# Recurrent block, local attention: inverse lengths as exp(-0.5 ln x) on ScalarE, queries scaled before the keys' parts are added on GpSimd

## The edit

In the attention, VectorE now raises the summed squares to at least 1e-24, directly after the sums, and ScalarE takes Ln of them and Exp with a factor of -0.5; before, ScalarE took Sqrt and VectorE the maximum with 1e-12 and the reciprocal, behind the shift of the scores. The layer norms in the layers do the same with their variance. A call names the table of ScalarE that has both functions, ahead of the layers, ahead of the last norm group in the net, and ahead of the next layer. On GpSimd the queries' scaling comes before the adding of the keys' parts. The renaming of semaphores and their counts is left out of the diff.

```diff
--- before.py
+++ after.py
@@ -46,6 +46,8 @@
 DI = int(C * 4 * 2 / 3)
 DCH = [(o, min(P, DI - o)) for o in range(0, DI, P)]
 QK_SCALE = 8.0
+LEAST_SQUARE = 1e-24
+LOG_AND_EXP = "natural_log_exp_and_others"
 FIRST_SEM = 150
@@ -1592,9 +1594,11 @@
                         reach(act, l, net_summed, 0)
                     nc.scalar.activation(square[:, 1], by_head(KEY_SLOT), ACT.Square).then_inc(k_squared, 1)
-                def roots(t):
-                    reach(act, l, summed, 2 * t + 2)
-                    nc.scalar.activation(root[:, t % 2], length[:, t % 2], ACT.Sqrt).then_inc(rooted, 1)
+                def invert(t):
+                    reach(act, l, guarded, t + 1)
+                    nc.scalar.activation(root[:, t % 2], length[:, t % 2], ACT.Ln).then_inc(logged, 1)
+                    reach(act, l, logged, t + 1)
+                    nc.scalar.activation(inverse[:, t % 2], root[:, t % 2], ACT.Exp, scale=-0.5).then_inc(inverted, 1)
                 def out_q(t):
                     reach(act, l, q_turned, t + 1)
@@ -1640,9 +1644,11 @@
                     nc.scalar.activation(squares[:, c % 2, :], centred[:, four(c), :].rearrange("p t n -> p (t n)"),
                                          ACT.Square).then_inc(squared, 1)
-                def norm_roots(g):
+                def norm_invert(g):
                     reach(act, l, norm_evened, g + 1)
-                    nc.scalar.activation(norm_root[:, cells(g)], norm_total[:, cells(g)], ACT.Sqrt).then_inc(norm_rooted, 1)
+                    nc.scalar.activation(norm_root[:, cells(g)], norm_total[:, cells(g)], ACT.Ln).then_inc(norm_logged, 1)
+                    reach(act, l, norm_logged, g + 1)
+                    nc.scalar.activation(norm_root[:, cells(g)], norm_root[:, cells(g)], ACT.Exp, scale=-0.5).then_inc(norm_inverted, 1)
                 def norm_out(c):
                     reach(act, l, backs, c + 1)
@@ -1656,19 +1662,20 @@
                         reach(act, l, added, t + 1)
                         low(t // 4, False)
-                def first_roots():
+                def first_invert():
                     square_of(1)
-                    norm_roots(0)
+                    norm_invert(0)
                 def square_next_q(t):
                     if t or not l:
                         square_q(t)
+                nc.scalar.preload_act_table_set(LOG_AND_EXP)
                 for l in range(LAYERS):
-                    steps((square_next_q, 0), (square_k, 0), (out_q, 1), (out_k, 1), (out_p, 2), (last(first_roots), 2), (roots, 0),
+                    steps((square_next_q, 0), (square_k, 0), (out_q, 1), (out_k, 1), (out_p, 2), (last(first_invert), 2), (invert, 0),
                           (out_v, 0), (raise_p, 1), (last(lambda: square_of(0)), 1), (out_o, 2), (shift_low, 4))
                     square_of(2)
-                    norm_roots(1)
+                    norm_invert(1)
                     reach(act, l, added, NT)
                     low(NCH - 1, False)
                     reach(act, l, fetched, 16 * FETCHES)
@@ -1683,12 +1690,14 @@
                         if 1 <= u and u + LATE - 1 < NCH:
                             square_of(u + LATE - 1)
                         if u == NCH - LATE + 1:
-                            norm_roots(2)
+                            nc.scalar.preload_act_table_set(LOG_AND_EXP)
+                            norm_invert(2)
                         if f == 1 and c + 1 < NCH:
                             norm_out(c + 1)
                         if f == 2 and c and l + 1 < LAYERS:
                             low(c - 1, True)
                     if l + 1 < LAYERS:
+                        nc.scalar.preload_act_table_set(LOG_AND_EXP)
                         l += 1
                         square_q(0)
                         l -= 1
@@ -1739,11 +1748,9 @@
                                             top[:, :].rearrange("p (h n) -> p h n", h=2).unsqueeze(3)
                                             .to_broadcast([P, 2, PAIRS, DH]), ALU.subtract).then_inc(shifted, 1)
-                def invert(t):
-                    reach(dve, l, rooted, t + 1)
-                    nc.vector.tensor_scalar(root[:, t % 2], root[:, t % 2], 1e-12, None, ALU.max).then_inc(guarded, 1)
-                    reach(dve, l, guarded, t + 1)
-                    nc.vector.reciprocal(inverse[:, t % 2], root[:, t % 2]).then_inc(inverted, 1)
+                def guard(t):
+                    reach(dve, l, summed, 2 * t + 2)
+                    nc.vector.tensor_scalar(length[:, t % 2], length[:, t % 2], LEAST_SQUARE, None, ALU.max).then_inc(guarded, 1)
                 def totals(t):
                     reach(dve, l, raised, t + 1)
@@ -1782,10 +1789,6 @@
                     nc.vector.tensor_scalar(norm_total[:, cells(g)], norm_total[:, cells(g)], 1.0 / C, EPS, ALU.mult,
                                             ALU.add).then_inc(norm_evened, 1)
-                def norm_invert(g):
-                    reach(dve, l, norm_rooted, g + 1)
-                    nc.vector.reciprocal(norm_root[:, cells(g)], norm_root[:, cells(g)]).then_inc(norm_inverted, 1)
-
                 def finish(c):
                     reach(dve, l, net_summed, NCHUNKS * (c + 1))
                     reach(dve, l, lows, c + 1)
@@ -1806,14 +1809,12 @@
                 def third_centre():
                     centre(2)
                     spread_of(1)
-                    norm_invert(0)
                     spread_of(2)
                     norm_even(1)
                 for l in range(LAYERS):
-                    steps((rotate_q, 0), (lengths, 0), (rotate_k, 0), (maxima, 1), (shift, 1), (last(first_centre), 1),
-                          (invert, 0), (add, 3), (totals, 1), (even, 1), (last(second_centre), 1), (last(third_centre), 2))
-                    norm_invert(1)
+                    steps((rotate_q, 0), (lengths, 0), (guard, 0), (rotate_k, 0), (maxima, 1), (shift, 1), (last(first_centre), 1),
+                          (add, 3), (totals, 1), (even, 1), (last(second_centre), 1), (last(third_centre), 2))
                     reach(dve, l, fetched, 16 * FETCHES)
                     for u, (c, f) in enumerate(units):
                         m = DCH[f][1]
@@ -1830,8 +1831,6 @@
                             centre(u + LATE)
                         if u == NCH - LATE:
                             norm_even(2)
-                        if u == NCH - LATE + 1:
-                            norm_invert(2)
                         if f == 1 and c:
                             finish(c - 1)
                     finish(NCH - 1)
@@ -1874,8 +1873,8 @@
                         reach(pool, l, ups, t // 4 + 1)
                 for l in range(LAYERS):
-                    steps((shift_up, 4), (lambda t: rotate(t, 0, q_parts, q_rotated), 0), (lambda t: rotate(t, 1, k_parts, k_rotated), 0),
-                          (lambda t: scale(t, 0, q_rotated, q_scaled), 0), (lambda t: scale(t, 1, k_rotated, k_scaled), 0))
+                    steps((shift_up, 4), (lambda t: rotate(t, 0, q_parts, q_rotated), 0), (lambda t: scale(t, 0, q_rotated, q_scaled), 0),
+                          (lambda t: rotate(t, 1, k_parts, k_rotated), 0), (lambda t: scale(t, 1, k_rotated, k_scaled), 0))
                     reach(pool, l, k_scaled, NT)
                     norm_scale(0)
                     reach(pool, l, norm_scaled, 1)
```

More of the change, by code:

```diff
@@ L1298, in layers @@
         p_turned, weighed, projected = st.sem("p_turned"), st.sem("weighed"), st.sem("projected")
-        q_squared, k_squared, rooted = st.sem("q_squared"), st.sem("k_squared"), st.sem("rooted")
+        q_squared, k_squared, logged = st.sem("q_squared"), st.sem("k_squared"), st.sem("logged")
         q_out, k_out, raised = st.sem("q_out"), st.sem("k_out"), st.sem("raised")
@@ L1319, in layers @@
         lows, ups, turned, summed_up, centres = (st.sem(n) for n in ("lows", "ups", "turned", "summed_up", "centres"))
-        squared, spread, norm_evened, norm_rooted, norm_inverted = (st.sem(n) for n in ("squared", "spread", "norm_evened", "norm_rooted", "norm_inverted"))
+        squared, spread, norm_evened, norm_logged, norm_inverted = (st.sem(n) for n in ("squared", "spread", "norm_evened", "norm_logged", "norm_inverted"))
         norm_scaled, backs, outs = (st.sem(n) for n in ("norm_scaled", "backs", "outs"))
@@ L1340, in layers @@
                 (k_turned, NT), (scored, NT), (p_turned, NT), (weighed, NT), (projected, NT), (q_squared, NT), (k_squared, NT),
-                (rooted, NT), (q_out, NT), (k_out, NT), (raised, NT), (p_out, NT), (o_out, NT), (v_out, NT), (q_parts, 2 * NT),
+                (logged, NT), (q_out, NT), (k_out, NT), (raised, NT), (p_out, NT), (o_out, NT), (v_out, NT), (q_parts, 2 * NT),
                 (k_parts, 2 * NT), (summed, 2 * NT), (guarded, NT), (inverted, NT), (topped, NT), (shifted, NT), (totalled, NT),
@@ L1344, in layers @@
```

(2 more changed lines are left out.)

## What the kernel has to compute

```python
def l2norm(t):
    return t / jnp.maximum(jnp.linalg.norm(t, axis=-1, keepdims=True), 1e-12)
...
def attn_layer(x, Wqkv, qs, ksc, Wo):          # 16 heads of 64, windows of 32
    q, k, v = jnp.split(x @ Wqkv, 3, -1)
    ...
    q = l2norm(q) * qs
    k = l2norm(k) * ksc
    q = q * cos * scale + rotate_half(q) * sin * scale
    k = k * cos * inv + rotate_half(k) * sin * inv
    out = local_attention(q, k, v)             # softmax over this window and the one before
    return out.transpose(0, 2, 1, 3).reshape(b, n, INNER) @ Wo

def ffn_layer(x, g, bln, W1, b1, W2, b2):
    mu = x.mean(-1, keepdims=True)
    var = ((x - mu) ** 2).mean(-1, keepdims=True)
    xn = (x - mu) / jnp.sqrt(var + 1e-05) * g + bln
    a, gate = jnp.split(xn @ W1 + b1, 2, -1)
    return a * jax.nn.gelu(gate, approximate=False) @ W2 + b2

for i in range(6):
    x = attn_layer(shift_tokens(x), ...) + x
    x = ffn_layer(shift_tokens(x), ...) + x
```

## Where the time went without the edit

| | |
|---|---|
| median of 3 runs | 5277.96 us (5277.02 to 5278.68) |
| the profiled execution: span | 5278.8 us |
| PE busy | 4696.7 us (89%) |
| DVE busy | 3759.8 us (71%) |
| ACT busy | 3210.9 us (61%) |
| POOL busy | 2077.7 us (39%) |
| L1847 POOL, adding of the parts, half a side, x768 | 1273 ns each |
| L1854 POOL, scaling of a side, x384 | 1903 ns each |
| L1593 ACT, squares of the keys, x192 | 1026 ns each |
| L1744 DVE, maximum with 1e-12, 32 numbers a token, between 3000 and 3200 us | 171 ns each |

### One profiled run, no edit

How to read it: one execution, slowest core, us unless ns; L and a number is a source line. 1 busy time by engine, 2 the same in 40 slices (tenths; PEclk the granted TensorE clock), 3 DMA queues, 4 the chain that set the end, 5 groups by cost and what they waited for, 6 DMA issues and landing times. The chain is left out here.

```text
span 5278.8 us, 167945 instructions
## 1 busy us (share of the span) xinstructions
PE 4696.7 (89%) x74448; PEld 2832.1 (54%) x74640; DVE 3759.8 (71%) x4672; ACT 3210.9 (61%) x3953; POOL 2077.7 (39%) x1499
## 2 busy tenths in 40 slices
PE   7868997997899699998998999989999999899998
PEld 5623334443333266655666466656665566646664
DVE  5668882334788488867887688858886788768885
ACT  5537673223677467765776577756776577657764
POOL 4330000002000156644665366635664566536651
PEclk9979997998999899999999999999999999999999
DMA  0021110002011111111111111111111111111110
GB/s 22 12 67 39 40 37 32 0 0 68 24 44 42 50 38 37 37 46 34 39 38 38 39 39 37 37 41 38 38 37 45 34 39 38 43 33 39 36 37 25
DMA packets 95780, 192.85 MB, mean 37 GB/s; under 512 B 27088, under 2 KB 45520, under 8 KB 93264
## 3 DMA queue, kind: packets, MB, share of 16 engines
q1 hardware_dynamic: 95056, 182.09, 13.4%
HBM read 60.36 MB, written 15.73 MB: 14 GB/s over the span
## 5 line engine op out<-in xcount | busy, mean ns | idle before, releaser
L1847 POOL TENSOR_TENSOR part_of_layer<-part_of_layer,sine_of_layer 128x512 f32<-128x512 f32 x768 | 960.7, 1273 | 964.6 <-DVE sine_of_layer L1709 964.6
L1854 POOL TENSOR_TENSOR part_of_layer<-part_of_layer,inverse_of_layer 128x1024 f32<-128x1024 f32 x384 | 722.5, 1903 | 142.0 <-DVE inverse_of_layer L1746 142.0
L965 ACT ACTIVATE prob_of_ca<-ps 128x1024 f32<-128x1024 f32 (+3 forms) x768 | 594.0, 814 | 261.8 <-PE ps L839 196.3
L1751 DVE TENSOR_REDUCE total_of_layer<-prob_of_layer 128x16 f32<-128x1024 f32 x192 | 234.2, 1220 | 414.8 <-ACT prob_of_layer L1621 414.8
L1706 DVE TENSOR_TENSOR part_of_layer<-ps,rope 128x1024 f32<-128x1024 f32 x384 | 466.1, 1214 | 10.0 <-ACT square_of_layer L1587 10.0
L1709 DVE TENSOR_TENSOR sine_of_layer<-ps,rope 128x1024 f32<-128x1024 f32 x384 | 465.6, 1212 | 0.0
L1427 PE MATMUL ps<-qkv,shifted 128*128 128x512 f32 x768 | 382.9, 621 | 82.9 <-ACT heads_out_of_layer L1617 69.4
L857 PE MATMUL ps<-keys_of_ca,queries_of_ca 64*128 64x512 bf16 (+3 forms) x1536 | 331.1, 342 | 130.1 <-DVE top_of_ca L997 60.8
L1505 PEld LDWEIGHTS ps<-prob_t_of_layer,mixed_of_layer 64*64 64x64 f32 x12288 | 336.8, 134 | 160.0 <-issue 150.9
L1414 PE MATMUL ps<-qkv,shifted 128*128 128x512 f32 x768 | 384.6, 623 | 27.7 <-POOL values_of_layer L1857 20.3
L1516 PE MATMUL ps<-heads_out_of_layer,wo 128*128 128x128 f32 x3072 | 386.1, 280 | 13.3 <-ACT heads_out_of_layer L1617 13.0
(11 more groups left out here) (206 smaller groups left out, 9882.0 us busy)
## 6 DMA issues: line engine op xcount, KB each, us to landing
mixed_of_layer<-values_of_layer SPq DMA_DIRECT2D x636, 128.0 KB
mixed_of_layer<-values_of_layer SPq DMA_DIRECT2D x264, 64.0 KB
queries_of_ca<-q_parts SPq DMA_DIRECT2D x384, 32.0 KB
keys_of_ca<-k_parts SPq DMA_DIRECT2D x384, 32.0 KB
qkv<-in_qkv SPq DMA_DIRECT2D x6, 1536.0 KB, 6.6
q_parts<-parts_of_ci SPq DMA_DIRECT2D x16, 384.0 KB, 2.6
k_parts<-parts_of_ci SPq DMA_DIRECT2D x16, 384.0 KB, 2.6
rope<-in_rope SPq DMA_DIRECT2D x6, 1024.0 KB, 9.1
```

The lines of the kernel that those rows point to most:

```text
L965: nc.scalar.activation(prob[:, i % 2, 2 * two:2 * two + 2, j:], ps[:, 2 * two:2 * two + 2, j:], ACT.Exp, scale=scale).then_inc(raised, 1)
L1847: nc.gpsimd.tensor_tensor(out, out, sine[:, side, :, (1 - to) * half:(2 - to) * half], ALU.add).then_inc(rotated, 1)
L1854: nc.gpsimd.tensor_tensor(part[:, t % 2, side], part[:, t % 2, side], by, ALU.mult).then_inc(scaled, 1)
```

## A guess before measuring

TensorE was to set the attention tile at 14.44 us once its 0.49 us gap closed. Gains of 94 (or about 85), 5 and 12 us were put at about 106 us in sum, giving 5172 us, range 5140 to 5205.

## Timing with the edit

Change in run time: -2.7%.

The changed kernel takes 5131.55 us (median of 4 runs, 5123.15 to 5139.0) against 5277.71 us: the ratio is 0.9725, 95% interval 0.9711 to 0.9739, 146 us less. The forecast was 5172 us with a range from 5140 to 5205 us: the direction was right, the gain was larger than the range allowed.

A forecast was written before the change was run, and what follows sets the result against it.

The forecast's parts named there:

- the wait ahead of the key projection closes: Attention tiles: without both table loads the head-output copy ends 1.28 us earlier, closing TensorE's 0.49 us gap; period 14.44 us.
- this is worth 0.49 us a tile, 94 us in all: 192 attention tiles at 0.49 us: 94 us, about 85 if the tiles at a layer's ends don't gain.
- the loop runs through VectorE's shift: Steady tile: the first gap hangs on the loop shift, table load, exponential, head-output copy, with a load of 1.28 us.
- VectorE's own loop, with the raised lower bound of the squares inside, stays below TensorE: Steady tile: VectorE's loop loses 1.28 of 2.20 us idle, gains the guard, about 13.9 us, just below TensorE.
- GpSimd has slack and its order matters only in the filling of a layer: GpSimd ends earlier and had slack; at layer starts, queries scaled during key rotation take 1.9 us off filling, some 12 us.
- the wait ahead of the back transposes closes: Layer ends: the first normalising scale no longer waits for VectorE, TensorE's 0.76 us wait closes; about 5 us in six layers.
- layer starts and ends gain: Six layers: about 5 us at the ends from the back transposes, some 12 us at the starts from earlier query scaling.
- The way to a slower kernel, loads between other functions: Two more loads on the path for half the tiles: 96 x 1.28 = 123 us, 5400 us; chance of slower 0.02.

## Looking back

### Why the forecast had the right direction and too small a gain

**The cause of the gain.** The change takes 146 us off mainly because ScalarE no longer loads a table ahead of the exponential of the scores. With only that load put back into the changed kernel it took 5268.9 us, against 5131.6 without and 5277.7 before. The load of 1.28 us stood in a loop of TensorE and ScalarE (on TensorE the key projection, the transposes of queries and keys, the scores and the values; then on ScalarE the copy of the values, the load, the exponential and the copy of the heads, for which the next key projection waits) that took 14.93 us a tile of 128 tokens. Without the load the loop would take 13.6, an estimate by subtraction, and TensorE's own chain, 14.17 us with its wait for the keys' copy still inside, sets the time. That it can do so takes the rest of the change too, as told below under the parts that don't add up.

The loads themselves are these, from the groups of the kernel before. Beside them stands what is called the evening of the probabilities here, VectorE's multiplication by the inverse totals:

```profile
L1621 ACT ACT_TABLE_LOAD x186 | 238.6, 1283 | 3.3
L1759 DVE TENSOR_TENSOR prob_of_layer<-prob_of_layer,total_of_layer 128x1024 f32<-128x1024 f32 x192 | 235.9, 1228 | 6.6
```

The Trainium skill, "ScalarE: Activation LUTs", section "Table sets: the hidden batching unit", states that Ln and Exp share a set and need one load. The trace agrees: no load is left between them or around the squares and copies of a tile. The section "What ACT_TABLE_LOAD costs" of the same page of the Trainium skill gives about 1283 ns for the load and about 2.66 us for a switch of sets with the drain. The first agrees with the row, 1283 ns. The second doesn't: in the kernel before ScalarE's next instruction started 1.31 us after the end of the one ahead of the load, in the median of 396 loads in the layers, and the measurement decides.

**The forecast, step by step.**

- That the wait ahead of the key projection closes and TensorE takes over the tile: right. The heads' copy now ends 0.68 us before it is needed.
- That this is worth 0.49 us a tile, 94 us in all: the term that was too small. A tile went from 14.92 to 14.17 us, 0.75. The forecast took the idle time that the profile shows as the cost of the wait. But from the start of the query projection to that of the key projection it was 2.47 us, a row of 1.98 and 0.49 idle, and back to back it is 1.82 (0.65 less); the step after, key projection to the turning of the queries, went from 1.82 to 1.72 us. With irregular tiles the mean gain was 0.66 us over 168 middle tiles; 192 tiles at 0.66 give 126 us where 94 stood. The profiled executions lie 154 us apart. The forecast's terms, 94, 5 and 12, come to 111 us (its own sum said 106), so this is 32 of the 43 us by which they fell short.
- That the loop runs through VectorE's shift: wrong, without effect on the sum. In the kernel before ScalarE's copy of the values ended at 3115.78 us and the shift at 3115.36, and it is that copy that the load, from 3115.80, followed.
- That VectorE's own loop, with the raised lower bound of the squares inside, stays below TensorE: right, but it is no constant. The bound took 0.38 us instead of the 0.17 forecast (about 0.2 with its wait), as it too has to wait until GpSimd's adding ends. The forecast also left out that the old maximum and the reciprocal, 0.17 and 0.35 us, go from VectorE.
- That GpSimd has slack and its order matters only in the filling of a layer, some 12 us: right on the filling, wrong on the steady tiles. With the keys' parts added first again, the kernel took 5190.0 us, 58 more. From a layer's first rotation to its first maxima it took 11 us more in six layers (114.4 against 103.5), by TensorE's wait for the scaled queries. In the steady tiles nobody waited for GpSimd's results; there VectorE's evening of the probabilities ran into GpSimd's scaling, it took 2.18 us on average over the kernel instead of 1.32, and a tile took 14.53 us. The new order and the early inverse lengths let GpSimd end its scaling 0.25 us after the evening starts, so only about 0.1 us is lost of it.
- That the wait ahead of the back transposes closes, about 5 us: right in the traces. These waits add up to 4.6 us before and to none after, and to 3.9 with the norms computed as before. In the time the norms' part can't be told from zero: with the norms as before the kernel took 5133.0 us, and its spread was 9 us.
- That layer starts and ends gain: right in direction, small, and a part was missing. In the profiled executions the first two tiles of the six layers became shorter by 16.9 us, the last (from tile 30 to tile 31) by 9.4, and the stretches behind them by 16.8. That is 43 us, and some 16 of them are these 24 tiles' share of the steady gain; for the 27 that are left the forecast had 17. The filling and the back transposes, the two that it had, make up 13 of them in these stretches. The other 14 lie in the first two tiles and the last, and the forecast had nothing there. The first two took 171.9 us with GpSimd's old order, 171.5 with the new one and 193.2 with the load ahead of the exponential put back, so in them it is that load again.
- The way to a slower kernel, loads between other functions: did not come. Only 23 loads are left in the layers. Its price was off as well: two loads of 1.28 us on the path in 96 tiles would be 246 us, not 123.

The parts don't add up as single terms: 137 us go with the load ahead of the exponential, 101 us with the load ahead of the logarithm and 58 us with GpSimd's order, in a gain of 146. Each of them put back leaves another loop to set the tile (14.93, 14.83 and 14.53 us in the median), and only with all three gone is it TensorE.

**The second effect, isolated.** A table load put ahead of Ln, into 2.7 us in which ScalarE was idle, cost 101 us (5232.4). With the load still there and GpSimd's scaling of the keys cut to one head of 16, the kernel took 5114.8 us, its middle tiles 14.32 us and the evening 1.22 us. So the load did no harm on ScalarE's path in the middle tiles; it gave GpSimd the inverse lengths later and so moved its scaling onto VectorE's evening.

What stays open is why single tiles of the changed kernel take 0.1 to 0.5 us more than 14.17, and with them the spread of its times (5123 to 5139 us). The kernel before stayed within 2 us in the 4 runs beside it, but ranged over 9 us in the 13 beside the experiments, so it isn't shown either that the change made the times less steady.

### What to carry to other kernels

Price a closed wait by the distance between the starts of the two steps with and without it, not by the idle that the profile shows: here 0.49 us of idle were worth 0.75. Ask of every load or copy whether it stands in the loop that sets the period, since of two equal loads in a tile one cost 137 us, and the other nothing on its own path in the middle tiles. And where GpSimd has slack, look at which VectorE instructions with two SBUF inputs run beside it before you move it: a result that nobody waits for can still hold up VectorE by the rest of one instruction.

### What the runs showed of the hardware

VectorE's multiplication with both inputs in SBUF (128x1024, the evening of the probabilities) and a GpSimd multiplication did not run at the same time. The former took 1.22 us alone. Where it started under a GpSimd operation it ended 1.08 us after that operation's end (both the 10th and the 90th percentile, in the changed kernel and in four edits of it), mostly 2.62 us long in the kernel with a load ahead of the logarithm and 2.98 at most in the one with more GpSimd work. In the kernel before it started only about 0.02 us before GpSimd's end and took its 1.22. GpSimd's 1.90 us became 2.88 when VectorE was ahead. VectorE's maximum of 32 numbers with a constant, one SBUF input, waited as well: in all 192 tiles of the changed kernel it started under a GpSimd addition, it ended 0.04 to 0.05 us after it, and it took 0.38 us on average. In the kernel before the same kind of instruction took 0.17. Its sums over SBUF (1.20 to 1.22 us) and its products of PSUM with a table kept their length beside GpSimd.

The Trainium skill, "SBUF — State Buffer", section "SBUF: two separate sides", says that VectorE and GpSimd share a port pair under an exclusive lock held for the whole instruction, which a VectorE operation takes with two SBUF inputs or in a mode that uses both ports, while the other "fully blocks". The numbers above agree with it for the multiplications. For the maximum they agree if it ran in such a mode, which the traces don't show.
